# Half of each adjacency tile from the third on is issued by ScalarE's queue

### Which function is being tuned?

```python
x = x + gnn(layernorm(x), adj)     # h = (1 + eps) * x + adj @ x;  relu(h @ W1 + b1) @ W2 + b2
x = x + ffn(layernorm(x))          # 6 experts of three matmuls, the best two of each node,
                                   # weighted by a softmax of the router's two best
# x: (8, 1024, 128) f32, adj: (8, 1024, 1024) f32
```

### Which lines change?

For the tiles from the third on, SyncE issues quarters 2 and 3 of the adjacency tile, and ScalarE issues quarters 0 and 1, after its copy of the last block that stood in the same half of `raw` (for the third and fourth tile, whose halves held blocks that ScalarE doesn't copy, at places in its start-up order). Both wait for the same semaphore and count.

```diff
@@ SyncE, reload_adj
-                    load_adj(sp, t, range(Q))
+                    load_adj(sp, t, (2, 3) if t >= 2 else range(Q))
@@ ScalarE
+            @in_turn_from(2)
+            def reload_adj(t):
+                act.wait_ge(s_tp, (t - 1) * MB)
+                load_adj(act, t, (0, 1))
...
             weight_high(2)
+            reload_adj(2)
             h_hi(0)
...
             router_hidden(0)
+            reload_adj(3)
             h_hi(1)
...
             adj_high(2, 7)
+            reload_adj(4)
...
                 adj_high(i + 3, 7)
+                reload_adj(i + 5)
                 exp_difference(i + 1)
```

### Where does the old version spend its time?

How to read it: one execution, slowest core, us unless ns; L and a number is a source line. 1 busy time by engine, 2 the same in 40 slices (tenths; PEclk the granted TensorE clock), 3 DMA queues, 4 the chain that set the end, 5 groups by cost and what they waited for, 6 DMA issues and landing times.

```text
span 452.1 us, 7902 instructions
## 1 busy us (share of the span) xinstructions
PE 424.0 (94%) x2414; PEld 355.2 (79%) x2414; DVE 353.0 (78%) x1017; ACT 328.7 (73%) x771; POOL 302.9 (67%) x267
## 2 busy tenths in 40 slices
PE   3488978999999999999999999999999999999996
PEld 3234657788888888888888888888888888887886
DVE  2357987989699897979798897979798895656843
ACT  1429877698878879798878779788878786566541
POOL 0417985988777886878787887878887865512221
PEclk9689899999999999999999999999999999999999
DMA  8999949968485867769684867769595123232261
GB/s 196 223 221 225 218 102 229 215 203 180 129 207 129 228 128 228 141 203 197 184 188 111 236 131 229 136 209 191 191 197 169 40 65 129 59 113 65 106 197 48
DMA packets 78054, 74.55 MB, mean 165 GB/s; under 512 B 9352, under 2 KB 71580, under 8 KB 78012
## 3 DMA queue, kind: packets, MB, share of 16 engines
q1 hardware_dynamic: 75282, 72.73, 65.5%
q10 hardware_dynamic: 2730, 1.32, 1.3%
HBM read 69.25 MB, written 4.78 MB: 164 GB/s over the span
## 4 chain that ended last, share of the span: by engine, by line
PE 71%; DMA 8%; DVE 7%; SPq 7%; issue 2%; POOL 2%; ACT 2%; ACTq 0%; POOLq 0%
PE bank L996 15%; PE bank L1097 14%; PE bank L997 14%; PE bank L998 14%; PE bank L1039 6%; DMA raw<-adj 5%; PE bank L1009 4%; DMA gate_all<-gate_rows 3%; SPq L297 3%; PE bank L1062 2%; SPq L250 2%; PE bank L1106 2%; PE bank L1046 1%; DVE h2e L617 1%; DVE weighed L664 1%
## 5 line engine op out<-in xcount | busy, mean ns | idle before, releaser
L441 POOL TENSOR_TENSOR adj_lo<-adjT,adj_hi 128x512 fp32r<-128x512 f32 x112 | 144.6, 1295 | 23.7 <-ACT adj_hi L788 23.7
L448 POOL TENSOR_TENSOR h1e_lo<-h1e,h1e_hi 128x512 fp32r<-128x512 f32 x48 | 62.8, 1309 | 65.4 <-ACT h1e L899 65.3
L617 DVE SCALAR_TENSOR_TENSOR h2e<-bank,neg_eb,gate_all 128x512 f32<-128x512 f32 x96 | 70.0, 729 | 34.6 <-DMA gate_all<-gate_rows 24.3
L553 DVE STREAM_TRANSPOSE adjT<-raw 128x512 f32<-128x512 f32 x128 | 86.7, 692 | 10.9 <-POOL raw L417 5.9
L1097 PEld LDWEIGHTS bank<-e_sb,h2e 128*128 128x128 f32 x768 | 92.1, 192 | 3.0
L1097 PE MATMUL bank<-e_sb,h2e 128*128 128x128 f32 x768 | 93.7, 275 | 0.0
L898 ACT ACTIVATE h1e_hi<-bank,bias_cols 128x512 fp32r<-128x512 f32 x96 | 65.7, 684 | 37.2 <-PE bank L998 37.0
L788 ACT ACTIVATE adj_hi<-adjT 128x512 fp32r<-128x512 f32 x112 | 68.2, 625 | 1.7 <-DVE adjT L553 1.7
L899 ACT ACTIVATE h1e<-bank,bias_cols 128x512 f32<-128x512 f32 x96 | 65.3, 680 | 0.0
L996 PE MATMUL bank<-adj_hi,xn_lo 128*128 128x512 f32 x112 | 46.9, 419 | 1.3 <-POOL adj_lo L441 1.2
L607 DVE TENSOR_TENSOR h1e_lo<-h1e,h1e_hi 128x512 fp32r<-128x512 f32 x48 | 39.5, 823 | 6.9 <-ACT h1e L899 6.5
(11 more groups left out here) (116 smaller groups left out, 794.6 us busy)
## 6 DMA issues: line engine op xcount, KB each, us to landing
raw<-adj SPq DMA_DIRECT2D x60, 512.0 KB, 9.4
gate_all<-gate_rows SPq DMA_DIRECT2D x48, 512.0 KB, 5.2
x<-x SPq DMA_DIRECT2D x16, 256.0 KB, 3.1
y_out<-y SPq DMA_DIRECT2D x16, 256.0 KB, 2.4
x_perm<-x SPq DMA_DIRECT2D x60, 64.0 KB, 2.1
raw<-adj ACTq DMA_DIRECT2D x4, 256.0 KB, 7.5
raw<-adj SPq DMA_DIRECT2D x4, 256.0 KB, 7.9
gate_rows<-gatesT SPq DMA_DIRECT2D x64, 9.0 KB
```

The lines of the kernel that those rows point to most:

```text
L441: nc.gpsimd.tensor_tensor(adj_lo[:, n % SLOTS, :], adjT[:, n % RING, :], adj_hi[:, n % SLOTS, :].bitcast(F32), ALU.subtract).then_inc(s_ad ...
L448: nc.gpsimd.tensor_tensor(h1e_lo[:, e % 2, :], h1e[:, e % 2, :], h1e_hi[:, e % 2, :].bitcast(F32), ALU.subtract).then_inc(s_h1lo["pool"], 1)
L553: v_.transpose(adjT[:, n % RING, :].rearrange("p (k i) -> p k i", i=32), src).then_inc(s_tp, 1)
L617: v_.scalar_tensor_tensor(out=h2e[:, e % 2, :], in0=z2[e % 2][:, :], scalar=neg_eb2[:, e:e + 1], in1=gate_all[:, t % 2, e, :], op0=ALU.max ...
```

### How fast was the old version?

| | before |
|---|---|
| median time | 453.21 us |
| the profiled execution's own time | 453.85 us |
| its span in the trace | 452.1 us |
| TensorE matmuls busy | 424.0 us (94%) |
| VectorE busy | 353.0 us (78%) |
| ScalarE busy | 328.7 us (73%) |
| GpSimd busy | 302.9 us (67%) |
| moved by DMA | 74.55 MB, mean 165 GB/s |

### What happened to the run time?

Run time stayed within half a per cent, down by 0.38%.

The kernel got faster by a little: the ratio to the kernel before is 0.9962, with a 95% interval from 0.9945 to 0.9978. On 454.0 us (the median of 20 runs of the kernel before, beside which it was measured) that is 1.7 us, from 1.0 to 2.5 us. The median after is 453.02 us (20 runs, 450.24 to 454.55); the two medians themselves lie 1.0 us apart.

What follows compares the result with a forecast made beforehand. The prediction took TensorE to bound the kernel from 100 us on, with open time only before that. It summed 453.2 + 0 (steady part) + 1.2 (ScalarE's start-up issues) - 0.7 (SyncE's earlier issues) = 453.7 us, range 452.0 to 456.3 us.

Steps and rivals of the forecast that it cites:

- the engines of the transfer are shared: no gain: Start-up, fifth adjacency tile: first half about 1 us later on ScalarE, second about 1 us earlier on SyncE, no gain.
- 1.2 us for ScalarE's issues in the start-up: Start-up: three issues of 1.2 us each push the residual chain; a third of 3.6 us reaches TensorE, +1.2 us.
- what SyncE's earlier issues give back: Start-up: SyncE's issues go out earlier and may give back some 0.7 us, taken off the sum.
- the 0.58 us of the early ones: ScalarE's early issues: 0.58 us each at the median, so about 1.2 us for each of 14 tiles.
- The steady part: After the start-up: ScalarE's idle 4.4 us takes the issues and tiles arrive early, so the change costs 0 us.
- the strongest way to slower: Second queue's traffic meets the gate rows ahead of TensorE's work: 0.5 us more in 12 tiles gives 460 us.
- the sum: Whole kernel: 453.2 + 0 + 1.2 - 0.7 = 453.7 us, so slightly slower.
- the chance of 0.67: Whole kernel: time changes by no more than 0.5%, chance 0.67; faster beyond that 0.10, slower 0.23.

### Why was the prediction wrong?

**The main cause.** In the start-up GpSimd, and through it TensorE, waits for the fifth adjacency tile, and with the change this tile lands sooner, because half of it goes by a second queue that writes the other half of the partitions. ScalarE's queue carries quarters 0 and 1 (partitions 0 to 63), SyncE's quarters 2 and 3 (64 to 127). From the issue of the first gate rows to the tile's last landing it took 15.8 us before and 13.7 us after, and GpSimd's wait fell from 3.40 to 2.09 us. With that tile alone on two queues the ratio was 0.9969 (0.9953 to 0.9984), and 0.9962 with all. With the same two queues and the same bytes, but both queues starting in one half of the partitions, the tile took 16.0 us, the wait was 3.71 us and the ratio 0.9994 (0.9967 to 1.0021).

How the tile gains its 2 us differs from trace to trace. With that tile alone on two queues, both halves moved together, 0.73 MB from 70 to 72 us. In the trace after the change ScalarE's half went out first, ahead of the gate rows and beside them, and had landed by 73.7 us; SyncE's half then moved by itself at the rate of one queue, from 74 to 76 us:

```profile
DMA packets 401, 0.41 MB, mean 206 GB/s; under 512 B 4, under 2 KB 399, under 8 KB 401
...
q1 hardware_dynamic: 401, 0.41, 111.2%
```

No run separates what the two halves and what the place ahead of the gate rows are worth there.

How much of the 1.7 us is the fifth tile's is not settled either. All tiles but the fifth on two queues gave 0.9987 (0.9971 to 1.0002), and this interval overlaps with that of the fifth tile alone. In the seven traces TensorE is busy 19.56 to 20.00 us from 80 to 100 us where the tile landed within 14.0 us, and 19.09 to 19.59 us where it took 15.4 us or more: about 0.5 us on average.

**The step that failed.** The prediction said of this tile that its first half goes out later and its second half earlier, that "the engines of the transfer are shared: no gain". The engines are shared and were read as busy before and after, but they weren't at their limit. On the third tile one queue at a time moves 0.41 MB in 2 us (205 GB/s), two queues in different halves move 0.75 MB (373 GB/s), two in the same half 0.43 MB (214 GB/s). A busy share of 111% beside 205 GB/s was no sign of a full memory path; in the same trace one queue moved 0.71 MB from 78 to 80 us at a share of 94.1%.

Nor did the first half go out later. Before, its two issues began 0.40 and 0.87 us behind SyncE's first issue of gate rows (L317); after, ScalarE's two began 0.61 and 0.26 us ahead of it, at 63.58 and 63.93 us. SyncE's rows before:

```profile
62.92 0.35 SPq L317 DMA_DIRECT2D gate_all<-gate_rows  x1
63.32 2.33 SPq L237 DMA_DIRECT2D raw<-adj  x4
```

and after:

```profile
64.19 0.36 SPq L317 DMA_DIRECT2D gate_all<-gate_rows  x1
64.59 1.11 SPq L237 DMA_DIRECT2D raw<-adj  x2
```

The Trainium skill states a rule that fits, on its page SBUF — State Buffer, in the section Door 1: The DMA port swizzle: a range of 32 or 64 partitions reaches eight of sixteen ports, and partitions 0 to 63 and 64 to 127 lie on different eights; with 205, 214 and 373 GB/s this case's traces agree. The same page of the Trainium skill, under "Can I just issue two DMAs to hit both halves?", says no, as two such transfers were only 6% faster than one. Here, on the third tile, they were 1.8 times as fast (0.75 against 0.41 MB in 2 us), when they came from two queues, and the measurement decides. The rule of the Trainium skill's page DMA: Bandwidth & Descriptors, under Rules for kernel authors, that spreading transfers over issuing engines doesn't help bandwidth, holds in this case only where both queues write the same half.

**The term that was mis-sized.** The prediction added 1.2 us for ScalarE's issues in the start-up and took off only 0.7 us for what SyncE's earlier issues give back. The issues cost next to nothing. Those of the third tile fell into 6.55 us in which ScalarE was idle; with one of the fourth tile's between, ScalarE's next operation began 0.52 us after the copy, as before the change. In ScalarE's timeline after the change the issues of the fifth tile run beside its arithmetic:

```profile
63.35 0.68 ACT L899 ACTIVATE h1e<-bank,bias_cols 128x512 f32<-128x512 f32 x1
63.58 0.32 ACTq L237 DMA_DIRECT2D raw<-adj  x1
63.92 0.63 ACT L788 ACTIVATE adj_hi<-adjT 128x512 fp32r<-128x512 f32 x1
63.93 0.51 ACTq L237 DMA_DIRECT2D raw<-adj  x1
64.49 0.30 ACT L848 ACTIVATE ve<-mv,ln_eps 128x4 f32<-128x4 f32 x1
```

From the copy (L788) to the next step (L848) it is 0.57 us; without the issues it was 0.52 (63.51 to 64.03 us). An issue took 0.35 us at the median, not the 0.58 us of the early ones that the prediction read.

**What held.** The steady part gains nothing: TensorE is busy 25.00 of 25.00 us from 175 to 200 us before and after, all four waits of GpSimd for adjacency tiles still lie in the start-up, and with the fifth tile alone on two queues, so that the eleven later ones are back on one, the gain is still 1.4 us. The gate rows, named as the strongest way to slower, still cause single stalls: between 225 and 275 us TensorE waits 0.83 and 0.15 us in the trace after and 0.17 us in the one before. With the later tiles back on one queue it waits 0.58 us there, so no run ties these stalls to the second queue. The prediction forecast 0.5 us more and the kernel took 1.7 us less. That 453.02 us lies inside the range of 452.0 to 456.3 us is no merit of the sum, whose sign was wrong; the chance of 0.67 went to the right case, a change of less than 0.5%.

**What stays open.** Between the two traces 0.8 us more was saved around 60 us: VectorE's low half of the second expert took 0.67 us instead of 1.45, and TensorE waited 0.24 us for it instead of 1.03. The operation before and after:

```profile
59.14 1.45 DVE L607 TENSOR_TENSOR h1e_lo<-h1e,h1e_hi 128x512 fp32r<-128x512 f32 x1
```

```profile
60.35 0.67 DVE L607 TENSOR_TENSOR h1e_lo<-h1e,h1e_hi 128x512 fp32r<-128x512 f32 x1
```

Before, it began at 59.14 us, while GpSimd ran its own subtraction (58.76 to 60.04 us), and ended 0.55 us after it. After, GpSimd came later, because it waited 0.49 us for the fourth tile, and VectorE began first. It was 0.67 and 0.75 us in the two kernels with the third and the fourth tile split over both halves, and 1.36 to 1.45 us in the five others. With only the fourth tile split it stayed at 1.36 us. With all tiles but the fifth split the operation was short and the ratio 0.9987 (0.9971 to 1.0002), so the times don't show that this saving counts, nor that it doesn't. The likely cause, that the two engines exclude each other there, was only read from these rows.

### What carries over to other kernels?

Look at which partitions a transfer writes before calling the DMA full: a rate of 205 GB/s with engines shown as busy was little over half of what two queues writing different halves of the partitions reached together (373 GB/s). Where a tile must be loaded in blocks of 32 partitions, put blocks of the lower and of the upper half on two queues, so that they overlap; the same two queues on one half gave no gain clear of noise. Expect something only where a landing is waited for: here that was the start-up, one tile above all, of a kernel that TensorE bounds afterwards. And a shorter wait need not shorten the kernel by as much: in the one trace with only that tile split the wait was 1.8 us shorter, and by the fourth tile's gate rows nothing of it was left.

### What was not expected of the hardware?

- Two queues moved 373 GB/s into different halves of the partitions and 214 GB/s into the same half, with the engines shown as busy at 109 to 111% in both.
- Issuing transfers from ScalarE's queue delayed its arithmetic by 0.05 us where it could be read, though the two issues took 0.83 us.
- VectorE's subtraction of 128x512 took 0.67 and 0.75 us in the two traces where it began ahead of GpSimd's subtraction, and 1.36 to 1.45 us in the five where GpSimd's was already running.
- The granted clock of TensorE was 0.70 from 50 to 55 us in the trace before and 0.66 in the trace after, a mixture of the two levels of 1.2 and 2.4 GHz, and 1.00 in all five experiments. In the trace before, TensorE had been busy 5.00 of 5.00 us ahead of it. Over the 20 runs of the kernel after, the mean clock lay between 0.979 and 0.992, which is one reason to compare stretches and not spans.
